# Macaron block with two attention batches: transfers that lay out the heads, order of the projections, place of the first batch's output

## What was changed

The transfers of a slot carry both sides at once, over both chunks for the groups 1 to 3; the first group is sent ahead, part by part. The two chunks of the second batch are interleaved on every engine (`attn_pair`), and `k_ready` is signalled ahead of the values. The first chunk's key and query projections of the second batch move to the end of the first batch's attention. Heads and output projection of the first batch move behind the second batch's attention. Buffers and banks are placed to fit (`q_hi`, `q_lo`, `k_hi` hold a whole batch; key remainders go over `xn_parts`).

```diff
@@ buffers and banks
-        q_stack = (w0_hi[...], w0_lo[...])
-        k_stack = [[parts[g // 2][:, g % 2, :] for g in range(G4)] for parts in (k_parts, k_spare)]
+        q_stack = [w0_parts[g // 2][:, g % 2] for g in range(G4)]
+        k_stack = [w0_parts[0][:, 2], sel0_all[...], w0_parts[1][:, 2], score_all[...]]
+        q_hi = gelu_parts[:].rearrange("p (i c) t -> p i (c t)", i=2)
+        q_lo = act_parts[:, 0:4, :].rearrange("p (i c) t -> p i (c t)", i=2)
+        k_hi = early[:].bitcast(F32R)
         def attn_banks(c):
-            return 4 * ((c + c // QC + 1) % 2)
+            return ((4, 5, 6, 7), (0, 1, 2, 3), (4, 5, 2, 3), (0, 1, 6, 7))[c]
@@ SyncE
-            def stack(kinds, g, c):
-                for kind in kinds:
-                    place = stack_place(kind, g, c)
-                    for slot in range(SLOTS):
-                        part = split(kind, c)[slot in LOW_SLOTS[kind // 2]]
-                        sp.dma_start(place[slot:128:SLOTS, :].bitcast(F32),
-                                     part[H * HD // G4 * g:H * HD // G4 * (g + 1), :].bitcast(F32))\
-                          .then_inc(s[f"stack{g}_loaded"], 16)
+            def stack(g, to, part, slots, at):
+                rows = slice(H * HD // G4 * g, H * HD // G4 * (g + 1))
+                for slot in slots:
+                    sp.dma_start(to[slot:128:SLOTS, :, at].bitcast(F32), part[rows].bitcast(F32))\
+                      .then_inc(s[f"stack{g}_loaded"], 16)
...
-                for g, c in ((0, first), (1, first), (0, second), (1, second), (2, first), (2, second), (3, first),
-                             (3, second)):
+                for c in range(QC * b, QC * (b + 1)):
+                    sp.wait_ge(s["q_hi_ready"], 2 * c + 2)
+                    stack(0, q_stack[0], q_hi[:, :, place(c)], (0, 1), place(c))
                     sp.wait_ge(s["q_lo_ready"], 2 * c + 2)
-                    stack((0, 1), g, c)
+                    stack(0, q_stack[0], q_lo[:, :, place(c)], (2, 3), place(c))
+                    sp.wait_ge(s["k_hi_ready"], 2 * c + 2)
+                    stack(0, k_stack[0], k_hi[:, :, place(c)], (0, 2), place(c))
                     sp.wait_ge(s["k_lo_ready"], 2 * c + 2)
-                    if g == 2:
-                        sp.wait_ge(s["norms_ready"], QC * (b + 1))
-                    stack((2, 3), g, c)
+                    stack(0, k_stack[0], xn_parts[:, :, chunk(c)], (1, 3), place(c))
+                sp.wait_ge(s["norms_ready"], QC * (b + 1))
+                for g in range(1, G4):
+                    stack(g, q_stack[g], q_hi, (0, 1), slice(0, L))
+                    stack(g, q_stack[g], q_lo, (2, 3), slice(0, L))
+                    stack(g, k_stack[g], k_hi, (0, 2), slice(0, L))
+                    stack(g, k_stack[g], xn_parts[:, :, L * b:L * (b + 1)], (1, 3), slice(0, L))
@@ TensorE: attn_first(c) is now keys_values(c), queries(c); attn_second(c) is latents, keys, values_in, norms
+            def attn_pair(c, d):
+                latents(c)
+                keys_values(d)
+                keys(c)
+                values_in(c)
+                queries(d)
+                latents(d)
+                norms(c)
+                keys(d)
+                values_in(d)
+                norms(d)
@@ TensorE: attn_fast(b)
                 for t in range(steps + 2):
                     if t < steps:
                         scores(2 * t)
+                    if t == steps and b + 1 < NB:
+                        pe.wait_ge(s[f"exped{b}"], UNITS - 2)
+                        keys_values(QC * (b + 1))
                     if t >= 2:
                         weigh(t - 2)
...
+                if b + 1 < NB:
+                    queries(QC * (b + 1))
                 turn(G4 * QC - 1)
@@ TensorE: attention()
                     if b >= 1:
-                        attn_first(QC * b)
-                        attn_first(QC * b + 1)
-                        attn_second(QC * b)
-                        attn_second(QC * b + 1)
+                        attn_pair(QC * b, QC * b + 1)
                     attn_bound(b)
-                    if b >= 1:
-                        attn_heads(b - 1)
-                        attn_out(b - 1)
                     attn_spread(b)
...
-                attn_heads(NB - 1)
-                attn_out(NB - 1)
+                for b in range(NB):
+                    attn_heads(b)
+                for b in range(NB):
+                    attn_out(b)
@@ ScalarE and VectorE: the same parts, with these orders in the second batch
+            def attn_pair(c, d):                  # ScalarE
+                keys_values(c); query_squares(c); latents(c); query_hi(c)
+                keys_values(d); key_squares(c); key_hi(c); query_squares(d)
+                latents(d); query_hi(d); values_out(c); key_squares(d); key_hi(d); values_out(d)
+            def attn_pair(c, d):                  # VectorE
+                query_decay(c); query_lo(c); key_decay(c); key_lo(c)
+                query_decay(d); query_lo(d); maxima(c); key_decay(d); key_lo(d); maxima(d)
```

More of the change, by code:

```diff
@@ L159, in build @@
         b_up1 = sb("b_up1", [128, E0])
-        raw_s = sb("raw_s", [128, 8, D])
+        early = sb("early", [128, 2, L])
+        raw_s, pw = early[:, 0, :].rearrange("p (w d) -> p w d", d=D), early[:, 1, :]
         sq_hi = sb("sq_hi", [128, 8, D], F32R)
@@ L173, in build @@
         ab = sb("ab", [128, 8])
-        pw = sb("pw", [128, L])
         zero1 = sb("zero1", [128, 1])
@@ L249, in lat_f, with place @@
             return tmp[0:LAT, c % 2, :]
[L251 to L260, removed]
+        def place(c):
+            return slice(c % QC * CH, (c % QC + 1) * CH)
         def squares(c):
@@ L390, in fixes, with stacks_in @@
             return 2 * (CH // 128) * (u // (2 * KB)) + 2 * (kb % (CH // 128)) + hp + 1
[L392 to L404, removed]
+        SLOTS = 4
+        def stacks_in(g, b):
+            return 16 * 2 * SLOTS * (QC if g == 0 else 1) * (b + 1)
         SMALL = [(raw_r[:, 0:E0], "router_w"), (raw_r[:, E0:E0 + E1], "gate_w"),
@@ L691, in attn_first, with query_hi @@
                 eng.wait_ge(s["q_decayed"], 2 * c + 2)
-                eng.activation(squares(c)[0], bank[:, o, :], ACT.Square, scale=SCALE).then_inc(s["q_sq_ready"], 1)
+                eng.activation(squares(c)[0], bank[:, attn_banks(c)[0], :], ACT.Square, scale=SCALE)\
+                   .then_inc(s["q_sq_ready"], 1)
+            def query_hi(c):
+                eng.wait_ge(s["q_decayed"], 2 * c + 2)
+                if c == 0:
+                    eng.wait_ge(s["proj_ready"], NC)
                 for i in range(2):
-                    eng.activation(split(i, c)[0], q_f[:, i, :], ACT.Copy).then_inc(s["q_hi_ready"], 1)
@@ L703, in attn_second, with key_squares, key_hi @@
+            def key_squares(c):
+                eng.wait_ge(s["k_ready"], c + 1)
+                eng.activation(squares(c)[1], bank[:, attn_banks(c)[3], :], ACT.Square).then_inc(s["k_sq_ready"], 1)
+            def key_hi(c):
+                if c == 0:
+                    eng.wait_ge(s["y_ready"], NC)
                 for i in range(2):
                     eng.wait_ge(s["k_decayed"], 2 * c + i + 1)
-                    eng.activation(split(2 + i, c)[0], k_f[:, i, :], ACT.Copy).then_inc(s["k_hi_ready"], 1)
+                    eng.activation(k_hi[:, i, place(c)], k_f[:, i, :], ACT.Copy).then_inc(s["k_hi_ready"], 1)
@@ L706, in attn_second, with values_out, attn_first @@
+            def values_out(c):
+                eng.wait_ge(s["v_ready"], c + 1)
                 eng.activation(values[:, TPC * (c % QC):TPC * (c % QC + 1), :, 0:HD],
-                               bank[:, o + 1, :].rearrange("p (t h d) -> p t h d", t=TPC, h=H), ACT.Copy)\
+                               bank[:, attn_banks(c)[1], :].rearrange("p (t h d) -> p t h d", t=TPC, h=H), ACT.Copy)\
                    .then_inc(s["v_copied"], 1)
+            def attn_first(c):
+                keys_values(c)
+                query_squares(c)
+                query_hi(c)
@@ new lines, in attn_second @@
+            def attn_second(c):
+                latents(c)
+                key_squares(c)
+                key_hi(c)
+                values_out(c)
+            def attn_pair(c, d):
+                keys_values(c)
+                query_squares(c)
+                latents(c)
+                query_hi(c)
+                keys_values(d)
+                key_squares(c)
+                key_hi(c)
+                query_squares(d)
+                latents(d)
+                query_hi(d)
+                values_out(c)
+                key_squares(d)
+                key_hi(d)
+                values_out(d)
@@ L1018, in lora, with query_decay @@
                         "add": lambda c: lora_out(r, c)}
-            def attn_first(c):
-                o = attn_banks(c)
-                eng.wait_ge(s["qkv_ready"], c + 1)
+            def query_decay(c):
```

(145 more changed lines are left out.)

142 lines of the change are left out of this document (40 added, 102 removed).

## What the kernel has to compute

```python
x = x + 0.5 * L0_ffn(layernorm(x))        # 16 experts, 4 picked per token
x = x + L0_attn(layernorm(x))             # long convolution, gelu, projection, norm
x = x + 0.5 * L0_ffn(layernorm(x))
x = x + 0.5 * L1_ffn(layernorm(x))        # base + low-rank experts, 2 picked
x = x + L1_attn(layernorm(x))             # the part that changes
x = x + 0.5 * L1_ffn(layernorm(x))

def L1_attn(x):                           # x: 2 batches x 1024 tokens x 128, 16 heads of 8
    q, k, v = x @ Wq, x @ Wk, x @ Wv
    latent = (k + v) @ W_down_kv          # 32 wide
    k_rec, v_rec = latent @ W_up_k, latent @ W_up_v
    scores = clip(heads(q) @ heads(k_rec).T * scale) * exp(-0.0001 * abs(i - j))
    return merge(softmax(clip(scores)) @ heads(v_rec)) @ Wo
```

## The kernel as it stood

| | us |
|---|---|
| median of three runs (lowest, highest) | 875.24 (867.11, 876.66) |
| the profiled execution's own time | 875.06 |
| its span in the trace | 873.3 |
| TensorE busy | 736.1 (84%) |
| ScalarE busy | 563.4 (65%) |
| VectorE busy | 504.8 (58%) |
| exponentials on ScalarE (L720, 256 of them) | 259.8, 1.162 each |

### Profiler output for the unedited kernel

The page is one execution under the profiler, slowest core; times in us unless marked ns, Lnnn a source line. Parts: engine busy times, 40 slices in busy tenths (PEclk is TensorE's granted clock), DMA queues, the critical chain, the costliest instruction groups (busy, mean ns, idle before and its releaser), DMA issues.

```text
span 873.3 us, 11392 instructions
## 1 busy us (share of the span) xinstructions
PE 736.1 (84%) x3738; PEld 438.8 (50%) x3738; DVE 504.8 (58%) x1263; ACT 563.4 (65%) x794; POOL 249.5 (29%) x282
## 2 busy tenths in 40 slices
PE   3988899888899899996865479999977499999867
PEld 2766677666677676785643223233334122332355
DVE  5898889887878888886654312223234122222365
ACT  4665757656565555544434279999942399999643
POOL 2565567556655554554111000000000000000030
PEclk9999999999999999999576669999985699999958
DMA  9000000000000000000001333200002333000001
GB/s 267 26 0 1 1 2 0 1 2 0 1 1 0 1 2 0 1 1 0 2 0 30 100 100 97 61 1 1 1 19 76 101 100 94 1 1 2 2 2 48
DMA packets 22862, 24.96 MB, mean 29 GB/s; under 512 B 5664, under 2 KB 14320, under 8 KB 22640
## 3 DMA queue, kind: packets, MB, share of 16 engines
q1 hardware_dynamic: 21648, 23.80, 10.3%
q0 software_dynamic: 224, 0.34, 0.2%
q10 hardware_dynamic: 928, 0.06, 0.1%
HBM read 6.35 MB, written 1.05 MB: 8 GB/s over the span
## 4 chain that ended last, share of the span: by engine, by line
ACT 26%; issue 12%; PE 12%; POOL 8%; SPq 5%; DVE 4%; DMA 0%; ACTq 0%; POOLq 0%; DVEq 0%
ACT raw_w L720 22%; POOL act_lo L535 7%; SPq L435 5%; PE bank L1469 2%; PE bank L1225 1%; PE bank L1454 1%; ACT xt L594 1%; PE bank L1226 1%; PE bank L1227 1%; PE bank L1265 1%; PE bank L1280 1%; POOL rstd L484 1%; PE bank L1281 1%; DMA sel<-xn_lo 0%; DVE stats L811 0%
## 5 line engine op out<-in xcount | busy, mean ns | idle before, releaser
L720 ACT ACTIVATE raw_w<-bank,minus_c 128x1024 f32<-128x1024 f32 x256 | 259.8, 1162 | 23.7 <-DVE bank L1106 20.1
L535 POOL TENSOR_TENSOR act_lo<-act,act_hi 128x512 fp32r<-128x512 f32 x128 | 169.1, 1321 | 161.3 <-ACT act_hi L656 158.1
L1106 DVE TENSOR_TENSOR bank<-bank,fix 128x256 f32<-128x256 f32 x128 | 55.2, 432 | 209.0 <-PE bank L1454 209.0
L642 ACT ACTIVATE glu<-bank,b_gate 128x512 f32<-128x512 f32 x128 | 88.1, 688 | 120.1 <-PE bank L1227 119.4
L1469 PE MATMUL bank<-raw_w 128*9 128x512 f32 x1024 | 140.4, 611 | 0.0
L1225 PE MATMUL bank<-xn_hi,w_hi 128*128 128x512 f32 x256 | 109.1, 426 | 25.7 <-DVE up L933 18.3
L933 DVE TENSOR_SCALAR up<-bank,b_up 128x512 f32<-128x512 f32 x128 | 95.4, 746 | 30.7 <-PE bank L1227 29.3
L1227 PE MATMUL bank<-xn_lo,w_hi 128*128 128x512 f32 x256 | 103.4, 404 | 0.0
L1226 PE MATMUL bank<-xn_hi,w_lo 128*128 128x512 f32 x256 | 103.1, 403 | 0.0
L656 ACT ACTIVATE act_hi<-act 128x512 fp32r<-128x512 f32 x128 | 80.0, 625 | 29.4 <-DVE act L946 28.8
L937 DVE SCALAR_TENSOR_TENSOR bank<-glu,bank 128x512 f32<-128x512 f32 x128 | 87.7, 685 | 14.3 <-ACT glu L642 14.3
(11 more groups left out here) (186 smaller groups left out, 1093.5 us busy)
## 6 DMA issues: line engine op xcount, KB each, us to landing
raw_w<-in_gate_up SPq DMA_DIRECT2D x4, 512.0 KB, 9.2
w_hi<-gelu_parts SPq DMA_DIRECT2D x32, 64.0 KB, 2.1
w_lo<-gelu_parts SPq DMA_DIRECT2D x32, 64.0 KB, 2.1
w_hi<-act_hi SPq DMA_DIRECT2D x24, 64.0 KB, 2.1
w_hi<-act_lo SPq DMA_DIRECT2D x24, 64.0 KB, 2.1
w_lo<-act_hi SPq DMA_DIRECT2D x24, 64.0 KB, 2.1
w_lo<-act_lo SPq DMA_DIRECT2D x24, 64.0 KB, 2.1
x_tok<-in_x SPq DMA_DIRECT2D x4, 256.0 KB, 4.2
```

The source lines that it names most:

```text
L535: pool.tensor_tensor(act_lo[:, j % NACT, :], act[:, j % NACT, :], act_hi[:, j % NACT, :].bitcast(F32), ALU.subtract).then_inc(s["lo_ready" ...
L642: eng.activation(glu[:, j % 2, :], bank[:, G, :], ACT.Gelu_apprx_sigmoid, bias=b_gate[:, e:e + 1]).then_inc(s["glu_ready"], 1)
L720: eng.activation(probs[:, u % NP, :], pair, ACT.Exp, bias=minus_c[:, b:b + 1])\
L1106: eng.tensor_tensor(pair, pair, turned, ALU.mult)\
```

## Expected

The prediction took SyncE's issue queue to bound the kernel in both attention lead-ins. Its sum was 875.2 - 6 (first lead-in) - 23 (second lead-in) + 3 (added end) = 849 us, range 840 to 860.

## On the chip

The edit saved 3.3% of the run time.

The kernel after took 842.8 us (median of four runs, 840.11 to 852.15) against 875.66 us; the ratio is 0.9665, 95% interval 0.957 to 0.976. A later session with six more runs of the same kernel gave 846.68 us against 869.92 us, a ratio of 0.9694 (0.963 to 0.976); the two slowest of the six lie over 1.5% above the fastest, count as slow runs and are left out of the ratio, though not of the median. The forecast was 849 us, range 840 to 860. The profiled execution took 842.96 us, its span is 841.2 us.

What follows compares the result with a forecast made beforehand.

Steps and rivals of the forecast that it cites:

- The first lead-in: Before the first batch's first score product: scores start near 499.7 instead of 505.7, 6 us sooner.
- The second lead-in: From the first attention's end to the second batch's scores, 45.6 us before: scores start near 665, about 23 us sooner.
- the compute chain: In the second batch's lead-in: it sets the length once the transfer queue is out of the way.
- the two interleaved chains: In the second batch's lead-in: the interleaved compute of the two chunks, put at 17 us.
- offset, branch and start: In the second batch's lead-in, behind the two interleaved chains: put at 4 us before scores start.
- The moved projection: First key projection of the second batch, moved into the first attention's end: delays that end by some 1.5 us.
- The added end: Behind the second attention: heads and output projection of two more chunks, 4.6 us for two now, partly overlapped, add 3 us.

## Looking back

### Why the prediction was right, and where its terms were off

The forecast was 849 us from 875.2; measured were 842.8 us, and 846.7 us when the same kernel was run again. The main cause is the one named: SyncE's transfer queue set both lead-ins of the attention (the stretches before the first score product of each batch), and the change took its issues out of the way. With the transfers alone put back as they were, the first lead-in grew by 4.0 us and the second by 15.3 us, and the kernel took 865.5 us. The engines' new order brings the rest of the second lead-in's gain: with the old order and the new transfers it was 31.07 us, against 46.45 before and 21.86 with both.

- **The first lead-in, forecast -6 us, measured -4.3.** The forecast let the landing take 2.1 us and scores start about 1 us after offset and landing. A transfer of both sides landed in 2.59 us, and 2.25 us passed between the landing and the scores, in which TensorE has only a flag to read and a branch to take. With transfers of one side and one chunk each, sent in the new order, the landing came 1.85 us later (491.25 instead of 489.40, in executions that agree within 0.3 us up to this lead-in) and the scores no later: the exponent's offset and the branch are the new limit there, not the queue.
- **The second lead-in, forecast about -23 us, with 1.5 us of delay in the attention's end counted in; measured -24.6 us, and +3.3 us in the first attention, so -21.3.** That the compute chain would take over was right: from the end of the first attention to the last maxima 16.9 us passed (forecast for the two interleaved chains: 17), and 4.2 us more to the scores (forecast for offset, branch and start: 4). What the forecast missed is a cost in the first attention: VectorE stood 2.84 us idle when it left the fast path, against 0.33 before. The change wrote the fallback's loop over groups out, four copies of its body instead of two, so more code has to be skipped; with the fallback cut to one group the idle time was 0.33 us and the attention 2.5 us shorter. The length is not all of it, as behind the second attention, with a fallback of the same length, VectorE waited 0.30 us. The moved projection itself, put at 1.5 us, cost only 0.5 to 0.8 us.
- **The added end, forecast +3 us.** The time behind the second attention did grow by 3.3 us, but mostly not for the reason given, so the size is luck. Up to the next layer's first statistics it grew from 5.63 to 6.27 us, and putting the first batch's heads and output back in the second lead-in shortened that to 4.52 us. So the moved work costs 0.6 to 1.8 us. The other 2.6 us lie in the last layer, whose code is not changed: the granted clock was 0.70 in its last 26 us instead of 0.79 in the last 23. This is not one odd execution. In all six traces with the new sending order the last layer took 45.6 to 46.1 us from those statistics on, with TensorE at 1.2 GHz until 33 to 34 us behind them; before, and with the transfers alone put back, it took 43.4 and 43.5 us, and TensorE was at 2.4 GHz again after 28 us. So this cost goes with the new sending order; why is left open. That the move pays is right: put back in the second lead-in, the same work lengthens it by 4.9 us and shortens the end by 1.75.
- **Not counted: the keys ahead of the values.** With the signal `k_ready`, which the change sends ahead of the values, ScalarE squares the first chunk's keys without waiting for the value products, which stood in the chain before with 1.72 us. From the experts' end to the second chunk of the first batch 2.1 us were gained, if the kernel before (76.53 us) is compared with a trace whose experts ended at the same time, that of the run with heads and output put back (74.46 us). No run isolates this signal, so that it is the cause is not shown. The other 2 us of that stretch (72.4 to 72.5 us) came only in the four traces whose experts ended early.
- **Not the change's: the experts.** 5.6 us of the traces' difference lie in the expert layers, ahead of the attention. There the granted clock between 240 and 280 us was 0.92 before and 1.00 after, that is, 2.4 GHz throughout after and part of the time 1.2 GHz before; in the 40 us ahead TensorE had been equally busy (33.80 and 33.81 us, at clocks of 0.91 and 0.96). With heads and output put back, and the expert code of the kernel after, it was 0.92 as well, and the experts ended at 405.75 us. Ten runs of the kernel after spread from 838.8 to 852.3 us, and their mean granted clock falls from 0.92 in the fastest to 0.90 in the slowest. That 842.8 lies 6 us under the forecast is therefore most likely chance of the clock. The change's own part in the traces is -4.3 for the first lead-in, +3.3 for the first attention, -24.6 for the second lead-in, +3.3 for the end and -2 for the stretch ahead of the second chunk: -24.3 us against the forecast's -26, with misses that partly cancel.

What made TensorE's clock fall in the experts of one execution and not of another is left open; both came with the same code.

On the skipped code: the Trainium skill, "Runtime: NRT & Kernel Launch", section "Instruction fetch mechanics", says that a taken branch to a target outside the window already fetched must wait for a transfer of instructions. The trace agrees in kind at the end of the first attention: 2.84 us with the long fallback, 0.33 us with the short one. Behind the second attention the long one cost 0.30 us, and no run shows that the 2.84 us are such a transfer.

### What to carry to other kernels

Where the chain of waits runs through one queue's issues, count the issues between the last producer and the first consumer, and send first what is consumed first; larger transfers matter where producers follow each other faster than the queue can issue. Price the new limit with everything that hid under the old one: here 2.25 us for a flag and a branch came out, and work that used to be free in the lead-in would have cost 4.9 us. Before two traces are subtracted, compare a stretch that the change does not touch, and over several traces: here the experts differed by 5.6 us within one kernel, while over 2 us in the unchanged last layer came with the new sending order in every trace.

### What the runs showed of the hardware

- An issue on SyncE's queue took about 0.59 us for 64 KB of one side and 0.61 us for 128 KB of both; landing took 2.1 and 2.6 us. So one transfer for two saves nearly a whole issue. Transfers of 256 KB in the following groups landed in 4.2 to 5.8 us by the median of each kind, several under way at once (two rows of the profile after: transfer, count, size, us to landing):

```profile
w_lo<-gelu_parts SPq DMA_DIRECT2D x8, 256.0 KB, 5.3
...
w_hi<-gelu_parts SPq DMA_DIRECT2D x8, 128.0 KB, 2.6
```

Their issues grew too: two of them took 1.23 us at first and 3.13 us after eight, which no run took apart. The timeline of the kernel after:

```profile
487.47 1.23 SPq L421 DMA_DIRECT2D w_hi<-gelu_parts  x2
...
497.18 3.13 SPq L421 DMA_DIRECT2D w_lo<-gelu_parts  x2
```

- Code that is never run can have a price: behind the first attention 2.5 us for VectorE to skip a fallback of four groups instead of one, paid in the profile as idle time with no releaser but "issue". Behind the second attention, with the same length, it was not paid (0.30 us).
- TensorE's clock came back later in an unchanged layer: 33 to 34 us behind its first statistics in six traces with the new sending order, 28 us in two with the old one, and the layer took 2.1 to 2.6 us longer.
